# A decoder kernel on one core: the fetch of each expert's weights moves to another place in the attention passes

## The chip, the core and the metric

The kernel runs on one core of a Trainium2 chip. The metric is the time of the whole program on the device in microseconds. TensorE (PE) multiplies matrices and transposes; VectorE (DVE), ScalarE (ACT) and GpSimd (POOL) do the elementwise work; SyncE (SP) here only issues transfers (DMAs). "The scores", "the maxima" and so on below are names of steps of this kernel.

## The reference

The input is 8 sequences of 256 tokens with 128 features, with a context of the same shape. Two layers follow each other:

```python
x = x + _L0_attn_ref(_layernorm(x), ...)            # 16 heads of 8, one shared key and value head
x = x + _L0_xattn_ref(_layernorm(x), ctx, ctx, ...) # 16 heads, keys and values from the context, biases
x = x + _L0_ffn_ref(_layernorm(x), ...)             # 8 experts, 128 -> 512 -> 128, the best 2 per token
x = x + _L1_attn_ref(_layernorm(x), ...)            # attention across the batch, and a dynamic convolution
x = x + _L1_xattn_ref(_layernorm(x), ctx, ...)      # 16 heads, context, relative bias
x = x + _L1_ffn_ref(_layernorm(x), ...)             # 8 gated experts, 128 -> 2 x 256 -> 128, the nearest 1
```

An attention is, for each of the 16 heads, `softmax(q @ k.T / sqrt(8)) @ v`. The softmax subtracts the row maximum.

## The kernel before

Five phases follow each other: `self_cross` (both attentions of layer 0: 16 units, a unit being one sequence in one attention), `ffn0`, `across`, `relative` (the second attention of layer 1: 8 units) and `ffn1`. The change is in the code that `self_cross` and `relative` share, `attention_phase`.

Each of these two is a pipeline over passes (`t` in `attention_steps`), one unit entering per pass, with 16 places in a pass, one for each head (`h`). In pass t the row maxima of unit t are found (first 16 heads of maxima matmuls, L716, reduced by VectorE at L683), and the scores of unit t-1 are computed (L723), 7 places behind. `attention_steps` writes one list `STEPS` of steps; each engine walks through it and executes what is its own, in that order, and waits only on semaphores. So a step's place in a pass sets the order on each engine and not the time. `TICK` is the table of the steps in every pass: an entry is the place, the step's name, the distance of its unit from t, and a piece.

The way of a unit's data: q and k come out of a projection (`qk`); ScalarE writes them and their first bf16 part (`read_qk`, L578 with a bias and L581 without), GpSimd cuts the second and third part (`cut`, L491, L492, L494). SyncE spills the parts to `scratch` in DRAM, six transfers per unit (L464), and loads them back in the stacked layout that the matmuls need, four transfers into `stackQ` and `stackK` (`load`, L441 and L445) after all spills of that unit have landed. There are four stacks of each. In pass t the stacks of unit t+1 are loaded and, later in the pass, unit t+2 is spilled. The row maxima of a unit are negated, turned and written by two small transfers into `stackQ` as two more rows (`read_negm`, L481, 8 KB each): the scores matmuls of the unit wait for them. All of these transfers are issued by SyncE on one queue.

On the side, the attention phases bring in the weights of the eight experts of the next feed-forward phase: SyncE loads expert e into one of two buffers `raw` (`weights_in`, L477: 512 KB in `self_cross`, 384 KB in `relative`), and GpSimd splits it into high and low parts in four pieces (`weights`, L977, L980, L978, L980). In `self_cross` an expert is split over two passes, two pieces in each; in `relative` it is split in one pass. GpSimd also computes the inverse roots for the layer norms of the second attention (`root`, L80 to L85, in passes 5 to 12 of `self_cross`), between two pieces of the split. VectorE uses them in `norm` (L662). In `relative` all roots are computed at the start.

The load of an expert waits, on SyncE, until the expert before the last is split, since it takes its buffer:

```python
elif kind == "weights_in" and v % (n // E) == 0:
    e = v * E // n
    if e >= 2:
        sp.wait_ge(s_split, WEIGHT_PIECES * (e - 1))
    sp.dma_start(raw[e % 2][:, :], experts.dram[e, :, 0:experts.cols]).then_inc(s_raw[e % 2], 16)
```

n is 16 in `self_cross`, where only even v lead to a load, and 8 in `relative`, where each v does.

Of the kernel before, what the change touches and what calls it, by code (L numbers as in the profile page):

```python
# [67 lines left out]
def newton_rsqrt(pool, done, base, var, gain, eps, y, t, power):  # L68
# [38 lines left out]
    (4, "out", -3, 0),  # L107
    (5, "read_out", -3, 0),
    (6, "pv", -2, 2),
    (8, "pv", -2, 3),  # L110
    (8, "norm", 3, 0),
    (9, "weights", 0, 1),
# [5 lines left out]
    (13, "pv", -1, 0),  # L118
    (14, "v", 2, 0),
    (14, "read_v", 2, 0),  # L120
    (14, "weights_in", 1, 0),
    (15, "split", 0, 0),
    (15, "stat", 4, 0),
)
# [72 lines left out]
def attention_steps(n):  # L197

    out = []

    def add(kind, v, k=0):
        if 0 <= v < n:
            out.append((kind, v, k))

    add("stat", 0)  # L210
    add("root", 0)
    add("warm", 0, WARM_FIRST)
    for kind in ("norm", "xnt", "read_xnt", "qk"):
        add(kind, 0)
    add("warm", 0, WARM_SECOND)
    add("stat", 1)
    add("read_qk", 0)
    add("root", 1)
    for kind in ("v", "read_v", "clear"):
        add(kind, 0)  # L220
    add("warm", 0, WARM_THIRD)
    add("warm", 1, WARM_LOADS)
    for kind in ("load", "weights_in", "fload"):
        add(kind, 0)
    for t in range(n + 3):
        for h in range(H):
            m = H * (t - 1) + h - SCORES_LAG
            add("scores", m // H, m % H)
            add("max", t, h)
            out.append(("heads", t, h))  # L230
            if t == 0 and h < SCORES_LAG:
                add("warm", 2, WARM_MAXIMA)
            if t == 0:
                for at, kind, v in FIRST_TICK:
                    if at == h:
                        add(kind, v)
            for at, kind, dv, k in TICK:
                if at == h and (kind not in ("stat", "root") or t + dv >= B):
                    add(kind, t + dv, k)
                    if t + dv == n - 1 and (kind, k) in WARM_LAST:  # L240
                        add("warm", n - 1, WARM_LAST[kind, k])
            for dt, at, kind, v in LATE_WEIGHTS:
                if t == dt and at == h:
                    out.append((kind, v, 0))
            for dt, at, (kind, units) in DRAIN:
                if t == n + dt and at == h:
                    out.extend((kind, u, 0) for u in units)
    return out


def attention_phase(nc, name, x_all, ident, layers, ctxT, scratch, stackQ, stackK, Vp, experts, front, first_load=None):
# [11 lines left out]
    with ExitStack() as ctx:  # L263
# [98 lines left out]
        s_split = sem("s_split")  # L362

        STEPS = attention_steps(n)
        SPLITS = WEIGHT_PIECES * E // n

# [2075 lines left out]
```

## Time and profile before

| | us |
|---|---|
| median of 3 runs | 823.32 |
| lowest and highest of them | 819.88, 826.23 |
| the profiled execution | 825.6 |
| its span, first to last instruction | 823.9 |
| its TensorE busy | 661.7 |
| its VectorE busy | 573.3 |
| its ScalarE busy | 402.6 |
| its GpSimd busy | 419.0 |

The profile shows one execution. Times within it are counted from its first instruction. The `self_cross` phase reaches from there to about 280 us and `relative` from about 570 to 720 us. A granted clock of 1.00 of TensorE is 2.4 GHz. The busy time of a whole run is a mean over five phases with different limits; a change within the attention phases is read in their passes.

### The profile page before, as it was taken

The page shows a single profiled execution, that of the slowest core. Times are in us where ns is not written, and L with a number is a line of the kernel's source. Part 1 is how long each engine was busy: PE and PEld are TensorE (multiplying, and loading weights), DVE is VectorE, ACT ScalarE, POOL GpSimd, SP SyncE. Part 2 cuts the span into 40 slices and gives each one's busy share as a digit, 9 for nine tenths or more (in the row PEclk, how much of TensorE's full clock was granted, in tenths as well). Part 3 has the DMA queues.
Part 4 walks back from the last instruction along what each step waited for, and adds up shares of the span by engine and source line. Part 5 has one row for each costly group of instructions (what it writes and reads, how often), then busy time and mean ns, then how long its engine had stood idle before and what let it go on. Part 6 is the DMA issues. An engine that isn't in the chain of part 4 may idle for free. (4 is left out here: it accounts for less than half of the span.)

```text
span 823.9 us, 16400 instructions
## 1 busy us (share of the span) xinstructions
PE 661.7 (80%) x5609; PEld 423.0 (51%) x5622; DVE 573.3 (70%) x1258; ACT 402.6 (49%) x870; POOL 419.0 (51%) x522
## 2 busy tenths in 40 slices
PE   7799989889989886999940857667799989787962
PEld 5345444344444475888840526666444444366751
DVE  5779889789877446545436779895589988635653
ACT  2258778678767402555520440101148877435430
POOL 5524435535540236777744439832545542344774
PEclk9869999999989887999985997879969999778996
DMA  7443435544450020111132000001565550010114
GB/s 181 125 114 96 116 88 122 132 110 114 111 141 3 1 53 18 56 53 53 53 106 53 24 1 0 1 1 38 136 169 138 140 152 24 1 53 21 53 53 125
DMA packets 73302, 62.37 MB, mean 76 GB/s; under 512 B 9766, under 2 KB 65126, under 8 KB 73094
## 3 DMA queue, kind: packets, MB, share of 16 engines
q1 hardware_dynamic: 69254, 53.19, 25.0%
q0 software_dynamic: 3968, 8.13, 3.2%
q8 instruction: 48, 0.79, 0.4%
q14 instruction: 32, 0.26, 0.1%
HBM read 34.69 MB, written 26.18 MB: 74 GB/s over the span
## 5 line engine op out<-in xcount | busy, mean ns | idle before, releaser
L683 DVE TENSOR_REDUCE self_cross_mx<-self_cross_maxP 128x2 f32<-128x512 f32 x256 | 162.9, 685 | 33.9 <-PE self_cross_maxP L716 32.9
L609 ACT ACTIVATE self_cross_prob<-self_cross_scoresP 128x512 f32<-128x512 f32 x256 | 142.9, 597 | 62.0 <-PE self_cross_scoresP L723 59.5
L716 PE MATMUL self_cross_maxP<-stackK,stackQ 54*128 54x256 bf16 x512 | 96.3, 291 | 10.1 <-DVE self_cross_mx L683 8.4
L723 PE MATMUL self_cross_scoresP<-stackQ,stackK 56*128 56x256 bf16 x512 | 92.0, 289 | 12.7 <-DMA stackQ<-self_cross_mparts 9.5
L683 DVE TENSOR_REDUCE relative_mx<-relative_maxP 128x2 f32<-128x512 f32 x128 | 81.8, 685 | 20.3 <-PE relative_maxP L716 19.8
L609 ACT ACTIVATE relative_prob<-relative_scoresP 128x512 f32<-128x512 f32 x128 | 71.5, 597 | 32.3 <-PE relative_scoresP L723 31.6
L830 PE MATMUL self_cross_outP<-self_cross_prob,Vp 128*32 128x256 f32 x1024 | 75.8, 418 | 0.0
L1380 POOL DMA_INDIRECT result_rows<-ffn_y,ffn_put x62 | 61.0, 984 | 21.8 <-issue 14.9
L1375 POOL DMA_INDIRECT ffn_front_xn<-token_rows,ffn_take x62 | 60.1, 969 | 23.5 <-issue 17.7
L1606 DVE TENSOR_TENSOR ffn_hlo<-ffn_hTP,ffn_hhi 128x512 fp32r<-128x512 f32 (+1 forms) x62 | 36.6, 590 | 46.8 <-ACT ffn_hhi L1463 46.8
L716 PEld LDWEIGHTS self_cross_maxP<-stackK,stackQ 54*128 54x128 bf16 x512 | 35.4, 97 | 62.0 <-DVE self_cross_mx L683 36.8
L491 POOL TENSOR_TENSOR self_cross_parts<-self_cross_qk,self_cross_parts 128x512 bf16<-128x512 f32 x15 | 17.3, 1155 | 81.6 <-ACT self_cross_parts L578 38.2
L1744 PE MATMUL ffn_yP<-experts_down,ffn_hhi 128*128 x202 | 55.5, 346 | 0.7 <-DVE ffn_hlo L1606 0.6
L716 PE MATMUL relative_maxP<-stackK,stackQ 54*128 54x256 bf16 x256 | 48.0, 291 | 4.5 <-DMA stackK<-part_scratch 3.0
L723 PE MATMUL relative_scoresP<-stackQ,stackK 56*128 56x256 bf16 x256 | 45.1, 287 | 6.3 <-ACT relative_prob L609 3.0
L1745 PE MATMUL ffn_yP<-experts_down,ffn_hlo 128*128 x202 | 45.1, 223 | 0.0
L723 PEld LDWEIGHTS self_cross_scoresP<-stackQ,stackK 56*128 56x128 bf16 x512 | 31.8, 97 | 24.6 <-DMA stackQ<-self_cross_mparts 11.2
L830 PEld LDWEIGHTS self_cross_outP<-self_cross_prob,Vp 128*32 128x32 f32 x1024 | 28.2, 115 | 27.9 <-issue 17.2
L1744 PEld LDWEIGHTS ffn_yP<-experts_down,ffn_hhi 128*128 128x128 f32 x202 | 38.4, 190 | 1.4 <-issue 1.4
L1745 PEld LDWEIGHTS ffn_yP<-experts_down,ffn_hlo 128*128 128x128 f32 x202 | 39.1, 193 | 0.0
L1990 POOL TENSOR_TENSOR across_cproduct<-across_vS,across_taps 128x1024 f32<-128x1024 f32 x16 | 33.8, 2134 | 5.9 <-PE across_convP L2331 5.7
L830 PE MATMUL relative_outP<-relative_prob,Vp 128*32 128x256 f32 x512 | 36.3, 404 | 0.0
(356 smaller groups left out, 1574.9 us busy)
## 6 DMA issues: line engine op xcount, KB each, us to landing
stackQ<-part_scratch SPq DMA_DIRECT2D x48, 192.0 KB, 3.3
part_scratch<-self_cross_parts SPq DMA_DIRECT2D x32, 192.0 KB, 2.4
stackK<-part_scratch SPq DMA_DIRECT2D x32, 192.0 KB, 4.9
part_scratch<-self_cross_parts SPq DMA_DIRECT2D x32, 128.0 KB, 2.1
self_cross_raw<-experts SPq DMA_DIRECT2D x8, 512.0 KB, 4.0
ffn_late<-result_rows SPq DMA_DIRECT2D x12, 256.0 KB, 4.0
part_scratch<-relative_parts SPq DMA_DIRECT2D x16, 192.0 KB, 2.4
relative_raw<-experts SPq DMA_DIRECT2D x8, 384.0 KB, 3.8
```

Source lines behind the costliest of these rows:

```text
L491: eng.tensor_tensor(parts[:, 1, :, :], qk32[:, :, :], parts[:, 0, :, :], ALU.subtract).then_inc(s_part, 1)
L609: act.activation(prob[q % 2][:, group_at(k), :, :].rearrange("p b c -> p (b c)"), scoresP[m % SBANKS][:, :, :].rearrange("p b c -> p (b c) ...
L683: dve.tensor_reduce(mx[v % 2][:, :, at:at + 1], maxP[m % MBANKS][:, :, :], AX.X, ALU.max).then_inc(s_max, 1)
L716: return pe.matmul(maxP[m % MBANKS][:, c, :], stackQ[v % STACKS][rows, h % HH, c * P:(c + 1) * P], stackK[v % STACKS][rows, keys_of(v, h), ...
L723: return pe.matmul(scoresP[m % SBANKS][:, c, :], stackK[v % STACKS][rows, keys_of(v, h), c * P:(c + 1) * P], stackQ[v % STACKS][rows, h % ...
L830: ins = pe.matmul(outP[32 * g:32 * g + 32, k // 2, :], Vp[v % VBUFS][:, c, at:at + VW], prob[k % 2][:, g, c, :], start=(not second and c = ...
L1375: pool.indirect_dma_start(xg[i % GATHERS], None, xtab, bass.IndirectOffsetOnAxis(ap=take[:, i:i + 1], axis=0)).then_inc(s_gather[i % GATHE ...
L1380: pool.indirect_dma_start(ytab, bass.IndirectOffsetOnAxis(ap=put[:, i:i + 1], axis=0), y[i % YBUFS][:, :], None)\
L1606: dve.tensor_tensor(hlo[i % 2][:, :], hTP[i % 2][:, 0:n_down * P], hhi[i % 2][:, :].bitcast(F32), ALU.subtract)\
L1744: pe.matmul(dst[:, 0:2 * P], hhi[i % 2][:, cols], both, start=(k == 0), stop=False, skip_group_check=True)
L1745: ins = pe.matmul(dst[:, 0:P], hlo[i % 2][:, cols], hi, start=False, stop=(gated and k == n_down - 1), skip_group_check=True)
L1990: pool.tensor_tensor(cproduct[m % 2][:, :, :].rearrange("p s (h d) -> p s h d", d=HD), vS[:, :, half, :].rearrange("p s (h d) -> p s h d", ...
```

## The change

The entry `weights_in` of the table of passes moves from place 14 (its unit one ahead of t) to place 7 (two ahead), and the load of v = 1 is added at the start, which is a load only in `relative`; in `self_cross`, v = 1 is odd and does nothing.

```diff
--- before.py
+++ after.py
@@ -107,6 +107,7 @@
     (4, "out", -3, 0),
     (5, "read_out", -3, 0),
     (6, "pv", -2, 2),
+    (7, "weights_in", 2, 0),
     (8, "pv", -2, 3),
     (8, "norm", 3, 0),
     (9, "weights", 0, 1),
@@ -118,7 +119,6 @@
     (13, "pv", -1, 0),
     (14, "v", 2, 0),
     (14, "read_v", 2, 0),
-    (14, "weights_in", 1, 0),
     (15, "split", 0, 0),
     (15, "stat", 4, 0),
 )
@@ -222,6 +222,7 @@
     add("warm", 1, WARM_LOADS)
     for kind in ("load", "weights_in", "fload"):
         add(kind, 0)
+    add("weights_in", 1)
     for t in range(n + 3):
         for h in range(H):
             m = H * (t - 1) + h - SCORES_LAG
```

On SyncE this is how it stands. A row names the transfer, its target and source (with the number of the buffer) and its shape; `self_cross_raw` is the buffer of the experts' weights, `mparts` are the negated maxima, `part_scratch<-self_cross_parts` are the spills.

First place: SyncE, `self_cross`, from the spills at the end of pass 5 to the first spill of pass 6, before and then now.

```order
L464 DMA part_scratch<-self_cross_parts1 128x3x256 x2
L464 DMA part_scratch<-self_cross_parts1 128x2x256 x2
L464 DMA part_scratch<-self_cross_parts1 128x256 x2
L477 DMA self_cross_raw1<-experts0 128x1024
L481 DMA stackQ1<-self_cross_mparts 2x8x256 x2
L441 DMA stackQ3<-part_scratch 48x2048
L445 DMA stackK3<-part_scratch 48x256
L441 DMA stackQ3<-part_scratch 48x2048
L445 DMA stackK3<-part_scratch 48x256
L464 DMA part_scratch<-self_cross_parts0 128x3x256 x2
```

```order
L465 DMA part_scratch<-self_cross_parts1 128x3x256 x2
L465 DMA part_scratch<-self_cross_parts1 128x2x256 x2
L465 DMA part_scratch<-self_cross_parts1 128x256 x2
L482 DMA stackQ1<-self_cross_mparts 2x8x256 x2
L442 DMA stackQ3<-part_scratch 48x2048
L446 DMA stackK3<-part_scratch 48x256
L442 DMA stackQ3<-part_scratch 48x2048
L446 DMA stackK3<-part_scratch 48x256
L478 DMA self_cross_raw0<-experts0 128x1024
L465 DMA part_scratch<-self_cross_parts0 128x3x256 x2
```

The load of `raw1` (expert 3), ahead of the rows of the maxima, has gone to pass 4; behind the stack loads there stands now the load of `raw0` (expert 4), which came at the end of pass 7.

Second place: SyncE, `self_cross`, pass 0 and the start of pass 1: stack loads of unit 1, spills of unit 2, the first rows of maxima.

```order
L441 DMA stackQ1<-part_scratch 48x2048
L445 DMA stackK1<-part_scratch 48x256
L441 DMA stackQ1<-part_scratch 48x2048
L445 DMA stackK1<-part_scratch 48x256
L464 DMA part_scratch<-self_cross_parts0 128x3x256 x2
L464 DMA part_scratch<-self_cross_parts0 128x2x256 x2
L464 DMA part_scratch<-self_cross_parts0 128x256 x2
L481 DMA stackQ0<-self_cross_mparts 2x8x256 x2
```

```order
L442 DMA stackQ1<-part_scratch 48x2048
L446 DMA stackK1<-part_scratch 48x256
L442 DMA stackQ1<-part_scratch 48x2048
L446 DMA stackK1<-part_scratch 48x256
L478 DMA self_cross_raw1<-experts0 128x1024
L465 DMA part_scratch<-self_cross_parts0 128x3x256 x2
L465 DMA part_scratch<-self_cross_parts0 128x2x256 x2
L465 DMA part_scratch<-self_cross_parts0 128x256 x2
L482 DMA stackQ0<-self_cross_mparts 2x8x256 x2
```

The load of expert 1 is now between the stack loads and the spills; before, it came in pass 1, behind the spills of unit 3.

Third place: SyncE, `relative`, from the spills at the end of pass 1 to the spills of pass 2.

```order
L464 DMA part_scratch<-relative_parts1 128x3x256 x2
L464 DMA part_scratch<-relative_parts1 128x2x256 x2
L464 DMA part_scratch<-relative_parts1 128x256 x2
L477 DMA relative_raw0<-experts1 128x768
L481 DMA stackQ1<-relative_mparts 2x8x256 x2
L441 DMA stackQ3<-part_scratch 48x2048
L445 DMA stackK3<-part_scratch 48x2048
L441 DMA stackQ3<-part_scratch 48x2048
L445 DMA stackK3<-part_scratch 48x2048
L464 DMA part_scratch<-relative_parts0 128x3x256 x2
L464 DMA part_scratch<-relative_parts0 128x2x256 x2
L464 DMA part_scratch<-relative_parts0 128x256 x2
```

```order
L465 DMA part_scratch<-relative_parts1 128x3x256 x2
L465 DMA part_scratch<-relative_parts1 128x2x256 x2
L465 DMA part_scratch<-relative_parts1 128x256 x2
L482 DMA stackQ1<-relative_mparts 2x8x256 x2
L442 DMA stackQ3<-part_scratch 48x2048
L446 DMA stackK3<-part_scratch 48x2048
L442 DMA stackQ3<-part_scratch 48x2048
L446 DMA stackK3<-part_scratch 48x2048
L478 DMA relative_raw0<-experts1 128x768
L465 DMA part_scratch<-relative_parts0 128x3x256 x2
L465 DMA part_scratch<-relative_parts0 128x2x256 x2
L465 DMA part_scratch<-relative_parts0 128x256 x2
```

Here too the load has gone from between the spills and the rows of the maxima to between the stack loads and the next spills, and it is the load of the next expert but one.

## Rows read from the trace of the kernel before

**Rows 1.** Stretches, passes 4, 6, 12; sum with 8, 10: start:end, length, busy, clock, DMA.
```profile
80.90:97.61 16.71, 15.13 (x160) 7.62 (x156) 13.69 (x29) 11.20 (x24) 6.47 (x6) 0.90 0.43 119
110.94:127.66 16.72, 13.32 (x153) 6.61 (x151) 13.78 (x30) 11.70 (x26) 7.45 (x12) 1.00 0.41 117
...
204.48:220.72 16.24, 14.08 (x146) 6.86 (x144) 13.14 (x26) 11.17 (x25) 7.46 (x13) 0.89 0.48 120
sum 86.62, PE 72.08 PEld 35.37 DVE 68.98 ACT 58.71 POOL 41.06; mean PE 14.42 PEld 7.07 DVE 13.80 ACT 11.74 POOL 8.21
```

**Rows 2.** Stretches, passes 5, 7 and 11; busy are PE, PEld, DVE, ACT, POOL.
```profile
97.61:110.94 13.33, 13.07 (x154) 6.79 (x152) 12.77 (x30) 11.40 (x25) 7.41 (x12) 1.00 0.30 84
127.66:140.95 13.29, 12.80 (x152) 6.58 (x151) 12.64 (x30) 11.58 (x26) 8.12 (x13) 1.00 0.51 121
...
191.19:204.48 13.29, 12.81 (x153) 6.57 (x151) 12.65 (x30) 11.41 (x25) 6.36 (x11) 1.00 0.49 114
```

**Rows 3.** Waits of PE, whole run: us in total, times, longest.
```profile
PE self_cross_scoresP L723 <- DMA stackQ<-self_cross_mparts: 9.5, 6, 2.1
...
PE self_cross_maxP L716 <- DVE self_cross_mx L683: 8.4, 15, 2.0
...
PE relative_scoresP L723 <- DMA stackQ<-relative_mparts: 2.8, 4, 1.2
```

**Rows 4.** Timeline of SP's issues, passes 6 and 7: start, length.
```profile
112.25 0.43 SPq L477 DMA_DIRECT2D self_cross_raw<-experts  x1
112.72 1.06 SPq L481 DMA_DIRECT2D stackQ<-self_cross_mparts  x2
...
130.20 0.32 SPq L441 DMA_DIRECT2D stackQ<-part_scratch  x1
...
131.50 0.42 SPq L445 DMA_DIRECT2D stackK<-part_scratch  x1
...
137.82 4.40 SPq L464 DMA_DIRECT2D part_scratch<-self_cross_parts  x6
```

**Rows 5.** Timeline of PE, pass 6; in brackets idle time before and what ended it.
```profile
116.94 0.40 PE L723 MATMUL self_cross_scoresP<-stackQ,stackK 56*128 56x256 bf16 x4 [1.68 <-DMA stackQ<-self_cross_mparts]
...
121.93 0.28 PE L716 MATMUL self_cross_maxP<-stackK,stackQ 54*128 54x256 bf16 x1 [1.45 <-DVE self_cross_mx L683]
```

**Rows 6.** Timeline of POOL, splits of passes 6 and 7.
```profile
116.39 1.04 POOL L977 TENSOR_TENSOR experts_up_hi<-self_cross_raw,self_cross_one 128x512 fp32r<-128x512 f32 x1 [5.03 <-DMA self_cross_raw<-experts]
...
119.66 1.26 POOL L980 TENSOR_TENSOR experts_up_lo<-self_cross_raw,experts_up_hi 128x512 fp32r<-128x512 f32 x1
...
132.01 1.29 POOL L980 TENSOR_TENSOR experts_down<-self_cross_raw,experts_down 128x512 fp32r<-128x512 f32 x1
```

**Rows 7.** Timeline of DVE, the normalisations of passes 6 and 7.
```profile
119.62 1.65 DVE L662 TENSOR_SCALAR self_cross_xn<-x_all,self_cross_mv,self_cross_rstd 128x128 f32<-128x128 f32 x2 [1.34 <-POOL self_cross_rstd L85]
...
133.34 0.60 DVE L662 TENSOR_SCALAR self_cross_xn<-x_all,self_cross_mv,self_cross_rstd 128x128 f32<-128x128 f32 x2
```

**Rows 8.** Stretches, passes 13 and 14 of `self_cross`.
```profile
220.72:233.71 12.99, 12.79 (x154) 6.65 (x150) 11.73 (x23) 11.35 (x25) 6.45 (x7) 1.00 0.52 124
233.71:250.22 16.51, 13.95 (x136) 6.32 (x136) 11.46 (x22) 9.49 (x19) 6.36 (x6) 0.79 0.41 104
```

**Rows 9.** Timelines of SP and of PE at the start of pass 1.
```profile
40.55 1.23 SPq L481 DMA_DIRECT2D stackQ<-self_cross_mparts  x2
...
43.03 0.39 PE L723 MATMUL self_cross_scoresP<-stackQ,stackK 56*128 56x256 bf16 x1
```

**Rows 10.** Stretches, passes 3 to 6 of `relative`: pass 3 and the sum.
```profile
628.79:641.96 13.17, 12.72 (x148) 6.60 (x150) 12.78 (x25) 11.05 (x23) 6.03 (x8) 1.00 0.51 136
...
sum 55.34, PE 50.69 PEld 25.47 DVE 50.20 ACT 43.27 POOL 26.01; mean PE 12.67 PEld 6.37 DVE 12.55 ACT 10.82 POOL 6.50
```

**Rows 11.** The page's DMA issues: count, KB each, median us from issue to landing.
```profile
stackK<-part_scratch SPq DMA_DIRECT2D x32, 192.0 KB, 4.9
...
self_cross_raw<-experts SPq DMA_DIRECT2D x8, 512.0 KB, 4.0
```

## The prediction

> **What bounds the kernel now.** Three views were read in this order. First the stretches of the attention phases, cut at the first row maximum of each of the 16 passes of the first attention phase (passes 0 to 15) and of the 8 of the second. The reader is to compare neighbours. Passes 5, 7, 9 and 11 last 13.33 us and three times 13.29 us, all at a granted TensorE clock of 1.00, which is 2.4 GHz [rows 2]. Passes 4, 6, 8, 10 and 12 do the same kind of work and last 86.62 us together, 17.3 us on average, with the clock at 0.90 in pass 4 and 0.89 in pass 12 [rows 1]. A fast pass is full: TensorE is busy 12.80 of 13.29 us and VectorE 12.64 [rows 2], so 13.3 us is close to what these two need and no fix of a transfer will take a pass far below it. What distinguishes the slow passes is that an expert's weights are fetched ahead of them, which happens in every second pass here, and in every pass of the second phase.
>
> Second, the waits of TensorE. The largest one inside the phases is the scores' wait for the transfer of the negated maxima into the query stack: 9.5 us in six waits in the first phase and 2.8 us in the second; the maxima waiting for VectorE come next with 8.4 us [rows 3]. Third, the timelines of four engines around pass 6, which show how one transfer makes both waits. SyncE issues the weights (512 KB) at 112.25 us and the maxima rows (8 KB each) at 112.72 [rows 4], on the same queue. The scores that need those rows start at 116.94, 4.22 us after that issue, after 1.68 us of an idle TensorE [rows 5]. Where no weights stand ahead, in pass 1, the rows are issued at 40.55 and the scores start at 43.03: 2.48 us [rows 9]. So the weights add 1.7 us to the landing of rows that stand on the path. The weights also hold GpSimd: it idles 5.03 us for them, splits the first piece at 116.39 and only then computes the roots of the next normalisation [rows 6]. VectorE waits 1.34 us for those roots, and its two normalisations then take 1.65 us, where they take 0.60 us in pass 7 [rows 7]; GpSimd's next split started at 119.66, at the same time [rows 6]. TensorE pays for that in turn: 1.45 us of waiting for VectorE at 121.93 [rows 5]. 1.68 and 1.45 make 3.13 of the 3.43 us by which pass 6 (16.72) is longer than pass 7 (13.29). In pass 4, which has no roots, one of the six waits for the rows (1.6 us on average) and a clock of 0.90 over 16.71 us (1.67 us lost) make 3.3 of 3.42 [rows 1, 3]. Both come from the same transfer, since the clock of the passes without it is 1.00.
>
> **What the change does.** No instruction is added or removed: eight loads of each phase stand elsewhere in SyncE's program. In the first phase load e stood behind the spills at the end of pass 2e-1; now it follows the stack loads of pass 2e-2, ahead of that pass's spills. The rows of the maxima then follow spills only, as in the odd passes before. Term by term:
>
> (a) Passes 4, 6, 8, 10 and 12 should look like their odd neighbours, which have the same matmuls, reductions and stack loads and no weights ahead of the maxima rows: 86.62 - 5 x 13.29 = 20.2 us gained [rows 1, 2]. The 0.43 us of issue on SyncE moves too and is nothing: it idles in mid-pass.
>
> (b) Pass 14 (16.51 us) against pass 13 (12.99): 3.5 us [rows 8]. Pass 14 has less to do than 13, so that more could come back; but TensorE arrives sooner, and part of its wait for the maxima rows would stay. I take 3.5 with 2.5 to 4.3 as ends. Pass 2 has the same weights ahead but no wait of TensorE for the maxima rows, and I count nothing.
>
> (c) The second phase. Its passes 3 to 6 take 55.34 us; four times pass 3 (13.17) is 52.68, so 2.7 us [rows 10], and the 2.8 us of waits for the maxima rows [rows 3] say the same. Ends 1 and 4: no norm roots are computed inside this phase, so that the second half of pass 6's loss above does not exist there.
>
> (d) A cost at the start. In pass 0 the load of expert 1 now stands between the stack loads for pass 1 and the spills for pass 2, with the first rows of maxima behind these. Those rows are needed the moment they land: the scores start 2.48 us after their issue [rows 9]. A 512 KB load lands 4.0 us after its issue [rows 11]; 1.5 us more than 2.48, and this is what it can add to what stands behind it. I take 1.5 us lost, between 0 (the spills are issued over more than 4 us and may let the queue catch up) and the whole 4.0. In the second phase expert 1's weights stood ahead of the maxima rows in that place before, and expert 2's do now: no difference. Its first two loads are now issued together at the start, ahead of nothing that is late.
>
> (e) The new neighbours in mid-pass. In pass 7 the stack loads are issued from 130.20 us on, the last at 131.50, and the spills from 137.82 over 4.40 us [rows 4]. The stack loads land a median of 4.9 us after their issue and the weights 4.0 [rows 11]. Wholly one after the other these end at 131.50 + 0.42 + 4.9 + 4.0 = 140.8 us: 3.0 us after the first spill is issued, and 1.4 before the last issue of spills ends at 142.2. Only the end of the spills matters, since the next stack loads and the maxima rows follow there; and the stack loads, landed by 136.8, have 4.1 us before the next pass at 140.95. Cost: nothing, with a backlog as the other end (rival 3).
>
> (f) The added wait. In the second phase the load of expert e stands behind a wait for the split of expert e-2, which now belongs to the pass just begun. Behind this wait stand all of the next spills. GpSimd, no longer waiting for weights, splits right after its cut, and SyncE first has the landing of the spills and four stack issues to go through. Nothing is lost, and in the first phase that split ended a pass before.
>
> (g) VectorE and GpSimd. The fetch in time moves GpSimd's roots and splits forward. In pass 7, where the weights were already there, the second split starts at 132.01 and lasts 1.29 us, to 133.30; the normalisations begin at 133.34 and take 0.60 us [rows 6, 7]. That is 0.04 us of air, and every pass from 5 to 12 would now be laid out like this one. Pass 7 is 13.29 us with it, so I take no cost; if they meet, VectorE loses up to 1.65 - 0.60 = 1.05 us in 8 passes, 8.4 us.
> The Trainium skill speaks of this: SBUF — State Buffer, section "SBUF: two separate sides", says that GpSimd and some VectorE instructions take one shared pair of ports as a lock for the whole instruction, and that the loser blocks fully. The rows with 1.65 against 0.60 us fit a lock. By that rule a nearer split could cost time at each meeting, against what this change gives.
>
> **Sum.** 20.2 + 3.5 + 2.7 - 1.5 = 24.9 us. The profiled execution took 825.6 us, 1.7 us around its span of 823.9 included; it lies 2.3 us above the median of 823.32. That makes 800.7 us for such an execution and 798.4 by the median; I say 800.
>
> **Rivals.**
> (1) The fast passes are fast because slow ones stand between them, with queues refilled during the stall; with no stall VectorE (12.64 of 13.29) or its meetings with GpSimd set the pace. For it: the air of 0.04 us, and the seldom idle VectorE. Against: pass 3 of the second phase takes 13.17 us between passes with stalls of their own of a fraction of a us. At 0.5 to 1.05 us in each of 12 passes, 6 to 12.6 us go: 807 to 813 us.
> (2) The waits for the landing go and nothing else: the lower clock and VectorE's lateness have another cause, which stays. Gain 9.5 + 2.8 less 1.5 us: 10.8, so about 813 us. Against it: the odd passes have neither.
> (3) Slower: the weights in mid-pass push the spills back, and the maxima rows behind them. The place is the moment at which these rows are issued, directly behind the last spill. If the queue carried the two halves of the stack loads (4.9 us each) and the weights (4.0) strictly in turn, it would be done 13.8 us after 130.20, at 144.0, 6.2 us after the first spill's issue; of such a backlog some would be left when the rows of maxima come, as 1.7 us is left of the weights now. From 24.9 / 12 = 2.1 us a pass on, in twelve passes, the gain is gone; at 3 us a pass 36 us are lost against the sum, about 837 us. Against it: two stack loads issued 0.9 us apart share a median of 4.9 us, so they do overlap, and the spills leave gaps between their issues.
> (4) The change does not do what it says, since the issue is held by another wait: no difference, 823 us. The order of SyncE's program shows the load moved, and GpSimd's rows show its buffer free in time.
> (5) More than the sum: pass 2 and the last passes at full clock, a shorter pass 14, nothing lost at the start: 3 to 6 us more, about 795 us.
>
> **Chances.** The forecast (797 to 805 us) 0.58; rival 1 0.17; rival 2 0.07; rival 3 0.03; rival 4 0.02; rival 5 0.13. A range from 793 to 811 us leaves out rivals 2 to 4 and part of 1, some 0.17. A measurement of this kernel tells 1%, some 8 us, from no change. Faster than 815 us: 0.93; within 1%: 0.04; slower: 0.03.
>
> **What would show it.** In the changed profile the weights are issued right behind stack loads; the scores' wait for the maxima rows is below 2 us in all; passes 4 to 12 last 13.2 to 13.5 us each, odd and even alike, at a clock of 1.00; GpSimd idles for the weights once at most; the first scores of all, in pass 1, start 3 to 5 us after their rows' issue. The forecast is wrong if even passes stay above 14 us (then look at VectorE's 1.65 us normalisations), or if TensorE waits for the query or key stack at a pass's start.

## The result and the profile after

The changed kernel takes 791.67 us (median of 4 runs, 788.79 to 794.98) against 823.38 us (819.88 to 826.23) before: a ratio of 0.9618, 95% interval 0.9563 to 0.9673, 31.7 us less. The forecast was 800 us with a range from 793 to 811; the median lies 1.3 us below the range. The profiled execution has a span of 788.8 us; before it was 823.9. A second pair of profiles, below, differs by 24.8 us, so the difference of one pair is uncertain by some us.

The passes of `self_cross`, cut in the same way (start:end, length, busy PE, PEld, DVE, ACT, POOL, clock, DMA): passes 4, 6 and 12 and the sum with 8 and 10, which answers to [rows 1]; passes 7 and 9 [rows 2]; passes 13 and 14 [rows 8]; pass 4 of `relative` and the sum of its passes 3 to 6 [rows 10].

```profile
79.73:92.95 13.22, 13.22 (x160) 6.89 (x156) 12.68 (x28) 11.19 (x24) 6.42 (x6) 1.00 0.55 151
106.45:119.74 13.29, 12.82 (x153) 6.58 (x151) 12.64 (x30) 11.58 (x26) 7.41 (x12) 1.00 0.54 148
...
186.93:199.54 12.61, 12.13 (x146) 6.37 (x144) 12.00 (x25) 11.18 (x25) 7.44 (x13) 1.00 0.66 154
sum 65.70, PE 63.79 PEld 33.02 DVE 62.61 ACT 57.10 POOL 37.52; mean PE 12.76 PEld 6.60 DVE 12.52 ACT 11.42 POOL 7.50
...
119.74:133.02 13.28, 12.80 (x152) 6.58 (x150) 12.63 (x29) 11.56 (x26) 8.12 (x13) 1.00 0.51 121
146.31:160.35 14.04, 13.19 (x152) 6.68 (x150) 12.83 (x29) 11.57 (x26) 8.10 (x13) 1.00 0.49 115
...
199.54:212.53 12.99, 12.79 (x154) 6.65 (x150) 11.73 (x23) 11.35 (x25) 6.45 (x7) 1.00 0.53 124
212.53:225.26 12.73, 11.29 (x136) 5.44 (x136) 11.37 (x22) 9.50 (x19) 6.32 (x6) 1.00 0.43 93
...
611.14:623.71 12.57, 12.57 (x152) 6.60 (x153) 11.94 (x25) 11.06 (x23) 7.05 (x8) 1.00 0.70 160
...
sum 49.64, PE 48.65 PEld 25.18 DVE 46.71 ACT 42.69 POOL 29.37; mean PE 12.16 PEld 6.29 DVE 11.68 ACT 10.67 POOL 7.34
```

The five slow passes went from 86.62 to 65.70 us and pass 14 from 16.51 to 12.73. All stand at a clock of 1.00. In pass 4 of `relative` TensorE is busy from end to end: 12.57 of 12.57 us. Passes 3 to 6 there went from 55.34 to 49.64 us, more than twice what was forecast.

TensorE's waits (total, times, longest), answering to [rows 3]:

```profile
PE relative_maxP L717 <- DMA stackK<-part_scratch: 3.5, 2, 2.4
PE self_cross_maxP L717 <- DVE self_cross_mx L684: 3.3, 13, 0.4
...
PE self_cross_scoresP L724 <- DMA stackQ<-self_cross_mparts: 0.9, 2, 0.5
PE relative_scoresP L724 <- DMA stackQ<-relative_mparts: 0.3, 1, 0.3
```

The waits for the maxima rows fell from 9.5 and 2.8 us to 0.9 and 0.3, those for VectorE from 8.4 to 3.3. The wait for the key stack in pass 1 of `relative` grew, from 1.2 to 2.4 us (first line). Around pass 6 the engines' rows (start, busy time, what ran) now read as follows, answering to [rows 4 to 7]. SyncE's queue:

```profile
107.75 1.06 SPq L482 DMA_DIRECT2D stackQ<-self_cross_mparts  x2
...
110.75 0.42 SPq L478 DMA_DIRECT2D self_cross_raw<-experts  x1
116.61 4.39 SPq L465 DMA_DIRECT2D part_scratch<-self_cross_parts  x6
```

TensorE at the start of the pass:

```profile
110.38 0.28 PE L724 MATMUL self_cross_scoresP<-stackQ,stackK 56*128 56x256 bf16 x1
```

GpSimd, the two halves of a split:

```profile
106.83 1.03 POOL L978 TENSOR_TENSOR experts_up_hi<-self_cross_raw,self_cross_one 128x512 fp32r<-128x512 f32 x1
...
110.10 1.27 POOL L981 TENSOR_TENSOR experts_up_lo<-self_cross_raw,experts_up_hi 128x512 fp32r<-128x512 f32 x1
```

VectorE's normalisations:

```profile
112.13 0.60 DVE L663 TENSOR_SCALAR self_cross_xn<-x_all,self_cross_mv,self_cross_rstd 128x128 f32<-128x128 f32 x2
```

The rows are issued at 107.75 us with only spills ahead. The scores start 2.63 us later with no idle time before them, so the landing took at most that; it was 4.22 us before. The weights follow the stack loads, 5.9 us ahead of the next spills. GpSimd splits without a wait in brackets, ends its second split at 111.37, and VectorE's two normalisations, 0.76 us later, take 0.60 us.

At the start, answering to [rows 9], first SyncE's queue and then TensorE's first scores:

```profile
34.04 0.42 SPq L478 DMA_DIRECT2D self_cross_raw<-experts  x1
34.57 3.95 SPq L465 DMA_DIRECT2D part_scratch<-self_cross_parts  x6
39.59 1.23 SPq L482 DMA_DIRECT2D stackQ<-self_cross_mparts  x2
```

```profile
42.05 0.39 PE L724 MATMUL self_cross_scoresP<-stackQ,stackK 56*128 56x256 bf16 x1
```

The weights stand ahead of the spills there, and the scores still start 2.46 us after their rows' issue.

### The profile page after: what moved, and what is told of

Read it like the earlier page. It is cut to its first block and busy times, and to the rows that moved or that the text cites. A ratio compares the mean times of both kernels' runs of the same rounds, so it can differ in the third digit from the quotient of the medians.

```text
span 788.8 us, 16413 instructions
## 1 busy us (share of the span) xinstructions
PE 648.8 (82%) x5622; PEld 419.0 (53%) x5622; DVE 563.4 (71%) x1258; ACT 399.8 (51%) x870; POOL 418.4 (53%) x522
## 5 line engine op out<-in xcount | busy, mean ns | idle before, releaser
L717 PE MATMUL self_cross_maxP<-stackK,stackQ 54*128 54x256 bf16 x512 | 91.7, 283 | 5.6 <-DVE self_cross_mx L684 3.3
L724 PE MATMUL self_cross_scoresP<-stackQ,stackK 56*128 56x256 bf16 x512 | 89.8, 282 | 4.3 <-ACT self_cross_prob L610 3.0
L1376 POOL DMA_INDIRECT ffn_front_xn<-token_rows,ffn_take x62 | 60.0, 969 | 23.5 <-issue 17.4
L831 PE MATMUL self_cross_outP<-self_cross_prob,Vp 128*32 128x256 f32 x1024 | 71.9, 400 | 0.0
L831 PEld LDWEIGHTS self_cross_outP<-self_cross_prob,Vp 128*32 128x32 f32 x1024 | 27.4, 112 | 26.1 <-issue 14.8
```

Of the source, the lines that this page charges most:

```text
L717: return pe.matmul(maxP[m % MBANKS][:, c, :], stackQ[v % STACKS][rows, h % HH, c * P:(c + 1) * P], stackK[v % STACKS][rows, keys_of(v, h), ...
L724: return pe.matmul(scoresP[m % SBANKS][:, c, :], stackK[v % STACKS][rows, keys_of(v, h), c * P:(c + 1) * P], stackQ[v % STACKS][rows, h % ...
L831: ins = pe.matmul(outP[32 * g:32 * g + 32, k // 2, :], Vp[v % VBUFS][:, c, at:at + VW], prob[k % 2][:, g, c, :], start=(not second and c = ...
L1376: pool.indirect_dma_start(xg[i % GATHERS], None, xtab, bass.IndirectOffsetOnAxis(ap=take[:, i:i + 1], axis=0)).then_inc(s_gather[i % GATHE ...
```

## The experiments

Phase lengths below run from the first row maximum of a phase to its last; the kernel before has 240.6 us in `self_cross` and 112.5 in `relative`, the changed one 215.2 and 105.7. "Even passes" are 4, 6, 8, 10 and 12 of `self_cross`. Where a diff says `n == 16`, `self_cross` is meant, with `n == 8` `relative`.

**Each phase alone.** From the kernel before: the table's entry is replaced by lines in `attention_steps`; `self_only` is shown, `relative_only` has 8 for 16 in all three places.

```diff
-    (14, "weights_in", 1, 0),
...
+    if n == 16:
+        add("weights_in", 1)
...
+            if h == (7 if n == 16 else 14):
+                add("weights_in", t + (2 if n == 16 else 1))
```

> The weights are fetched early in the first attention phase alone; the second is as before. If the gain is made of passes, from the first row maximum to the last the first phase should take 215 us (240.6 before, 215.2 with the whole change) and the second 112.5 as before: about 25 us less than before, a ratio of 0.970. If part of the gain came from elsewhere (the stretch between the phases was 3.4 us shorter in the profile of the changed kernel), the phases would not account for it, and the ratio would be 0.965 or lower.

Measured: 798.53 us, ratio 0.9706 (0.9665 to 0.9748); `self_cross` 216.3 us, `relative` 115.0.

> The weights are fetched early in the second attention phase alone. The prediction gave this phase 2.7 us; the profile of the changed kernel shows 6.8 (112.5 to 105.7). If these belong to the change, the ratio is 0.992 and the phase takes 105.7 us with its passes 3 to 5 at 12.6; if they were borrowed from the first phase or from the run, the phase takes 109 or more and the ratio is 0.996 or above.

Measured: 814.84 us, ratio 0.9931 (0.9893 to 0.9970); `self_cross` 235.0 us, `relative` 106.7, its passes 3 to 5 at 12.57, 12.56 and 12.56. The parts, 2.94% and 0.69%, add up to 3.6% of the 3.8%. The 0.69% is not far above the 0.4% by which two equal programs differ below; that the second phase's gain is its own rests on its passes.

**Rows first, weights right behind them.** From the kernel before: the landing is mended, but GpSimd has its weights later still.

```diff
-    (14, "weights_in", 1, 0),
...
+            if h == 1 and t >= 1:
+                add("weights_in", t)
```

> The weights are issued directly behind the rows of the maxima instead of directly ahead of them, so the rows land first, but GpSimd gets the weights 1 to 2 us later than before. Theory: late weights cost in three ways, the landing of the rows, the late roots, and the splits that meet VectorE's normalisations. Then only the first goes: scores wait for no rows, but normalisations still take 1.5 us and more, slow passes of the first phase last 14.5 to 16.5 us and passes 3 to 5 of the second about 13: 8 to 16 us less than before, a ratio of 0.98 to 0.99. Rival: the late landing is all there is, and GpSimd's lateness only follows; then this order gives nearly the whole gain, a ratio of 0.962 to 0.966.

Measured: 820.64 us, ratio 0.9988 (0.9946 to 1.0030): no gain at all, less than either theory. The passes say why. Here are 4, 6, the sum of the even ones, and 14:

```profile
79.75:92.93 13.18, 13.18 (x160) 6.84 (x156) 12.67 (x28) 11.19 (x24) 6.47 (x6) 1.00 0.53 151
106.27:127.18 20.91, 15.00 (x153) 7.16 (x151) 14.66 (x29) 12.38 (x27) 9.50 (x14) 0.84 0.33 93
...
sum 96.08, PE 72.52 PEld 35.17 DVE 70.80 ACT 60.50 POOL 46.51; mean PE 14.50 PEld 7.03 DVE 14.16 ACT 12.10 POOL 9.30
...
241.97:255.08 13.11, 11.81 (x144) 5.55 (x140) 11.89 (x23) 9.56 (x19) 6.38 (x6) 1.00 0.55 131
```

VectorE's wait for the roots (total, times, longest), and the one of pass 6 in its timeline:

```profile
DVE self_cross_xn L663 <- POOL self_cross_rstd L85: 19.0, 5, 4.6
```

```profile
116.24 1.64 DVE L663 TENSOR_SCALAR self_cross_xn<-x_all,self_cross_mv,self_cross_rstd 128x128 f32<-128x128 f32 x2 [4.20 <-POOL self_cross_rstd L85]
```

Passes 4 and 14, which compute no roots, are mended (13.18 and 13.11 us for 16.71 and 16.51). Passes 6, 8, 10 and 12 are worse, 20 to 21 us, since the weights come later for GpSimd, and the roots stand behind them: VectorE waits 4.20 us where it waited 1.34 [rows 7]. So there are two costs, and each is large.

`relative`, without roots, takes 107.2 us, and passes 2 to 6 of it 64.8 (68.9 before, 62.6 in the changed kernel). Here two things are mended at once: the rows land in time, and the splits now start so late that they miss the normalisations. What stays is a third meeting. The late splits push GpSimd's cuts onto VectorE's two steps on the maxima (L689 and L691). In pass 4:

```profile
647.65 0.59 DVE L663 TENSOR_SCALAR relative_xn<-x_all,relative_mv,relative_rstd 128x128 f32<-128x128 f32 x2
...
653.98 0.93 DVE L689 TENSOR_SCALAR relative_mcut<-relative_mx 128x32 bf16<-128x32 f32 x1
```

```profile
653.72 1.16 POOL L493 TENSOR_TENSOR relative_r<-relative_qk,relative_parts 128x512 f32<-128x512 f32 x1
```

The step L689 takes 0.35 us at that place in the changed kernel. Passes 3 and 4 last 13.28 us each, not 12.55 and 12.57, and TensorE waits for these steps (1.2 us in three waits) where it has no such wait in the changed kernel. This is read from the trace; no run takes this meeting away alone.

**Roots ahead of the split.** The other half alone, on the kernel before: GpSimd no longer holds the roots behind the weights.

```diff
+    (2, "root", 3, 0),
     (2, "weights", 0, 0),
...
-    (3, "root", 3, 0),
```

> The kernel before, with the loads where they were, but on GpSimd the roots of a pass stand ahead of the split that waits for the weights. Theory: of the loss in passes 6, 8, 10 and 12 (69.9 us together before) the roots' lateness is one part and the rows' landing another. VectorE then waits for no roots, the rows still land behind the weights, and these passes become like pass 4, 16.3 to 16.7 us each: 3 to 5 us gained, a ratio of 0.995. If the roots were the cause of the whole loss in these passes, they would fall to 13.3 us and the ratio to 0.980.

Measured: 815.27 us, ratio 0.9940 (0.9900 to 0.9980), 5.3 us less: about what was expected. In the profile `self_cross` takes 230.2 us, 10.3 less than in the first profile of the kernel before, as passes 6, 10 and 12 take 15.2, 14.8 and 14.0 us at a full clock, not 16.5. But two more profiles with the first phase as before, `before_again` and `relative_only`, have 237.1 and 235.0 us there, so the roots are worth 5 to 10 us. In `relative`, which this edit leaves as it was, pass 5 alone took 17.4 us at a clock of 0.90.

**Both halves, with the weights as late as ever.** The kernel before with the two edits above together:

```diff
+    (2, "root", 3, 0),
     (2, "weights", 0, 0),
...
-    (3, "root", 3, 0),
...
-    (14, "weights_in", 1, 0),
...
+            if h == 1 and t >= 1:
+                add("weights_in", t)
```

> The kernel before with both: the weights directly behind the rows of the maxima, and on GpSimd the roots ahead of the split. The weights are as late as before for GpSimd. Theory: landing and roots are the two large costs in the first phase, so its passes 4 to 12 take 13.2 to 13.5 us and the phase about 216 us; the second phase stays at 107 as in the run with the weights behind the rows; a ratio of 0.963 to 0.967, though no weights are early. If late splits alone cost much, the passes with them stay above 14 us and the ratio above 0.972.

Measured: 791.99 us, ratio 0.9681 (0.9625 to 0.9737). Its passes 4 and 6 and the sum of the even ones:

```profile
79.12:92.31 13.19, 13.19 (x160) 6.86 (x156) 12.67 (x28) 11.19 (x24) 6.47 (x6) 1.00 0.55 151
105.65:118.95 13.30, 12.83 (x153) 6.58 (x151) 12.65 (x30) 11.58 (x26) 7.47 (x12) 1.00 0.52 136
...
sum 65.71, PE 63.77 PEld 32.96 DVE 62.61 ACT 57.12 POOL 37.80; mean PE 12.75 PEld 6.59 DVE 12.52 ACT 11.42 POOL 7.56
```

GpSimd's wait for the weights of `relative` (total, times, longest):

```profile
POOL experts_up_hi L978 <- DMA relative_raw<-experts: 44.4, 7, 7.2
```

The even passes have the changed kernel's 65.70 us and pass 14 12.7, though GpSimd idles for the weights longer than ever (44.4 us in `relative`; 29.8 before). Late weights as such cost nothing in the first phase; what they stood in front of did. In `relative` (108.5 us) 2.8 us stay, with the steps on the maxima beside GpSimd's cuts again (0.80 us for L689 in pass 4).

**The landing alone, from the other side.** The changed kernel with a second, unread load of 512 KB (384 KB in `relative`) in the old place.

```diff
+            if h == 14:
+                add("junk_in", t + 1)
...
+                    sp.dma_start(junk[:, :], experts.dram[e, :, 0:experts.cols]).then_inc(s_junk, 16)
```

> The changed kernel with a second load of the same expert's weights, into a buffer that nobody reads, in the old place between the spills and the rows of the maxima. GpSimd has its weights on time; only the landing of the rows is late again. Theory: passes 4, 6, 8, 10, 12 and 14 of the first phase go back to about 16 us by this alone (1.6 us of waiting and a lower clock), the second phase to 109 to 111 us: 17 to 23 us lost again, a ratio of 0.983 to 0.99. Rival: the landing is a small part, 1.6 us a pass without an effect on the clock, and 10 us are lost, a ratio of 0.974.

Measured: 819.27 us, ratio 0.9984 (0.9943 to 1.0026). Passes 4 and 8, the even sum and pass 14:

```profile
78.83:93.82 14.99, 13.54 (x160) 6.91 (x156) 12.86 (x28) 11.19 (x24) 6.41 (x6) 1.00 0.59 168
...
135.41:152.46 17.05, 14.77 (x152) 7.29 (x150) 12.82 (x29) 11.57 (x26) 8.09 (x13) 0.90 0.61 156
...
sum 76.28, PE 67.20 PEld 34.01 DVE 63.51 ACT 57.08 POOL 37.40; mean PE 13.44 PEld 6.80 DVE 12.70 ACT 11.42 POOL 7.48
...
221.32:239.45 18.13, 15.31 (x136) 6.68 (x136) 11.47 (x23) 9.50 (x19) 6.31 (x6) 0.72 0.40 95
```

TensorE's waits for the rows, in both phases:

```profile
PE self_cross_scoresP L735 <- DMA stackQ<-self_cross_mparts: 11.4, 7, 2.6
PE relative_scoresP L735 <- DMA stackQ<-relative_mparts: 5.3, 4, 2.4
```

`self_cross` takes 230.3 us, 15.1 more than without it, and the even passes 76.28, as with the roots ahead (76.34). These are two routes to one state, with the roots in time and the landing late. Over the profiles of this study the first phase took 235.0 to 240.6 us as it was before, 230.2 and 230.3 in that state, and 214.0 to 218.3 with both mended: the landing is 12 to 16 us of the gain, the roots 5 to 10. `relative` lost 12.3 us, among them a pass 5 of 18.1 us at a clock of 0.81; that is more than the old place ever cost there, probably because the transfer now comes on top of the early one; no run separates the two.

**Splits that meet the normalisations.** From the changed kernel, in `relative` alone: GpSimd begins the splits of a pass only after seven of its maxima.

```diff
+                    if k == 0 and not first_load:
+                        pool.wait_ge(s_max, H * v + 7)
```

> The changed kernel, but in the second phase GpSimd begins the splits of a pass only when seven maxima of it are reduced, so that they meet VectorE's normalisations. Weights and rows are on time. Theory: the normalisations take 1.5 to 1.9 us instead of 0.68 in passes 1 to 4, passes 3 and 4 last 13.0 to 13.3 us instead of 12.56, and the phase 108 instead of 105.7: 2 to 3 us lost, a ratio of 0.964. If the meeting costs nothing, since TensorE sets the pace, the phase stays at 105.7.

Measured: 794.23 us, ratio 0.9708 (0.9654 to 0.9762); `relative` 109.0 us, 3.3 more. Its pass 4:

```profile
615.14:629.26 14.12, 12.80 (x150) 6.50 (x150) 13.96 (x24) 11.63 (x24) 7.04 (x8) 1.00 0.56 136
```

VectorE around and in that pass:

```profile
614.11 1.10 DVE L693 SCALAR_TENSOR_TENSOR relative_mcut<-relative_mx,relative_mcut 128x32 bf16<-128x32 f32 x1
...
619.20 1.90 DVE L686 TENSOR_REDUCE relative_mx<-relative_maxP 128x2 f32<-128x512 f32 x3
621.02 1.99 DVE L665 TENSOR_SCALAR relative_xn<-x_all,relative_mv,relative_rstd 128x128 f32<-128x128 f32 x2
```

GpSimd in the same stretch:

```profile
614.01 1.16 POOL L495 TENSOR_TENSOR relative_parts<-relative_r,relative_parts 128x512 bf16<-128x512 f32 x1
619.97 1.04 POOL L980 TENSOR_TENSOR experts_up_hi<-relative_raw,relative_one 128x512 fp32r<-128x512 f32 x1 [4.80 <-DVE relative_mx L686]
621.09 1.27 POOL L983 TENSOR_TENSOR experts_up_lo<-relative_raw,experts_up_hi 128x512 fp32r<-128x512 f32 x1
```

The pass is 1.55 us longer than 12.57 with every transfer on time. VectorE's normalisations take 1.99 us beside a split; its step on the maxima (L693) takes 1.10 us beside GpSimd's last cut, where it took 0.19 in the changed kernel. Its reductions from PSUM stay as they are: the three from 619.20 us on, beside the split at 619.97, take 0.63 us each. Where this wait moved the splits, it moved what follows on GpSimd too, so that both meetings belong to the price. Pass 3 is longer by as much (14.21 us for 12.55), pass 2 is not (13.00 in both), and passes 5 and 6, without normalisations, keep theirs.

**The load out of pass 0.** From the changed kernel: that load is placed in pass 1 behind the stack loads.

```diff
-    (7, "weights_in", 2, 0),
...
+            if h == 7 and t == 1:
+                add("weights_in", 2)
+            if h == 7 and t >= 1:
+                add("weights_in", t + 2)
```

> As the changed kernel, but the load that it puts into pass 0 of each phase comes in pass 1, behind the stack loads there. The prediction counted 1.5 us lost for it in the first phase. Theory now: the queue catches up and nothing is lost there, so the first phase stays at 215.2 us; in the second phase TensorE's wait for the key stack in pass 1 (2.4 us in the changed kernel, 1.2 before) falls to 1.2, so the whole is about 1 us faster than the changed kernel. Rival, the prediction: 1.5 us more come back in the first phase too.

Measured: 791.46 us, ratio 0.9611 (0.9564 to 0.9658); `self_cross` 216.0 us, `relative` 107.9. Nothing came back in the first phase, against the prediction; nor did the second gain, where pass 1, which now has two loads in it, waits 1.7 us for the key stack and the first two passes took 34.2 us (31.0 in the changed kernel). Those two passes vary from 30.4 to 34.3 us over the profiles of this study, so the expected 1 us cannot be seen; whether it exists is open.

**Second profiles, and the best of both.** `mix` has the order of the two halves in `self_cross` and the early weights in `relative`.

```diff
+    (2, "root", 3, 0),
     (2, "weights", 0, 0),
...
-    (3, "root", 3, 0),
...
-    (14, "weights_in", 1, 0),
...
+    if n == 8:
+        add("weights_in", 1)
...
+            if n == 16 and h == 1 and t >= 1:
+                add("weights_in", t)
+            if n == 8 and h == 7:
+                add("weights_in", t + 2)
```

> The kernel before, a second profile. It tells how far a profile differs from the next one of the same program. If the 3.4 us between the phases are the run's, that stretch (last maximum of the first phase to first of the second) differs from 320.9 us by as much. In the other runs that left the second phase as it was, its passes 2 to 6 took 71.4 and 73.0 us against 68.9 in the first profile, so 69 to 73 are expected here, and 240 to 242 for the first phase.

> The changed kernel, a second profile, for the same purpose: 215 us for the first phase, 61 to 63 for passes 2 to 6 of the second (62.6 in the first profile), and a ratio of 0.96 to 0.966.

> The best of both: in the first phase the weights directly behind the rows of the maxima and the roots ahead of the splits (214.0 us there), in the second the early weights of the changed kernel (105.7). If these add up, 1 to 2 us less than the changed kernel, which is at the edge of what three rounds tell. If the early weights of the first phase were worth something beyond the landing and the roots, it is slower than the changed kernel.

Measured, beside the same runs of the kernel before (821.57 us): 819.73 us, ratio 0.9963 (0.9935 to 0.9990), for the kernel before under its second name; 792.96 us, 0.9639 (0.9596 to 0.9682), for the changed one; 793.21 us, 0.9640 (0.9596 to 0.9684), for the mix. The first of these is a difference of 0.4% between equal programs: intervals here are a little too narrow. The mix is no faster. Between the phases the second profiles took 318.2 us (before) and 318.4 (changed), where the first took 320.9 and 317.3: those 3.6 us of the first pair belong to the runs. Passes 2 to 6 of `relative` took 69.2 and 62.6 us, as in the first profiles (68.9 and 62.6); passes 0 to 3 of `self_cross` 57.6 and 60.4 (59.2 and 57.7 in the first).

Much of the difference between the two pairs lies in pass 0 of `self_cross`. Here it is in the kernel before, twice in the changed kernel and in the mix:

```profile
21.66:39.59 17.93, 14.24 (x75) 6.64 (x73) 13.65 (x25) 5.08 (x10) 10.06 (x9) 0.83 0.44 131
...
22.07:38.63 16.56, 12.73 (x75) 6.27 (x73) 13.59 (x25) 5.08 (x10) 10.07 (x9) 0.89 0.53 149
...
21.73:44.06 22.33, 18.86 (x75) 8.94 (x73) 13.49 (x24) 5.08 (x10) 10.06 (x9) 0.50 0.41 114
...
22.19:44.52 22.33, 18.86 (x75) 8.95 (x73) 13.48 (x25) 5.08 (x10) 10.06 (x9) 0.52 0.34 97
```

One and the same program took 16.56 us there at a clock of 0.89 and 22.33 us at 0.50, and the mix, which has no load in that pass, took 22.33 us as well. So this is not the change. It makes the second pair's difference 6 us smaller than the first one's (17.93 to 16.56 there, 17.71 to 22.33 here), and what decides the clock in that pass was not found.

## Why the prediction was wrong

The direction, the mechanism and the largest term held. The size did not: 24.9 us were forecast and 31.7 measured (28.6 in the runs of the second profiles), outside the range on the fast side.

(a) **Held.** Even passes: 20.2 us forecast, 20.9 measured in the first pair and 19.2 in the second (84.90 to 65.68). The odd passes were the right model because TensorE and VectorE fill them, so they leave no room for a debt to the passes between; rival 1 falls, with 13.28 or 13.29 us in passes 6, 7, 8, 10 and 11, and 13.30 in all of 6 to 11 in the run with both halves. That the loss is landing plus roots, and the lower clock a consequence, is shown by the runs that mend one of them: 76.3 us with the roots in time, 65.7 with both. The decomposition of single passes was rougher than it looked. The 1.67 us that the text put down to the clock in pass 4 belong to that one execution: with the same code and a wait of 1.7 us pass 4 kept a clock of 1.00 in the second profile of the kernel before and took 15.21 us, and 14.97 in `relative_only`, where the first showed 16.71.

(b) **Held.** 3.5 forecast, 3.8 and 3.4 measured.

(c) **The failed step.** 2.7 us were forecast for the second phase, 6.3 came in its passes 2 to 6 in the first pair, 6.6 in the second, and 6.8 and 6.7 in the phase as a whole. Pass 3 of that phase was taken as a pass without the trouble, and it had the trouble: in `relative` every pass has weights ahead of it and splits in it, so the trace of before holds no clean one. The text said that the second half of the loss "does not exist there" since no roots are computed; the roots are absent, but the splits meet the normalisations all the same. The rows were there to be read, in pass 4 of `relative` in the kernel before (VectorE, then GpSimd):

```profile
648.65 1.80 DVE L662 TENSOR_SCALAR relative_xn<-x_all,relative_mv,relative_rstd 128x128 f32<-128x128 f32 x2
```

```profile
648.53 1.27 POOL L980 TENSOR_TENSOR experts_up_lo<-relative_raw,experts_up_hi 128x512 fp32r<-128x512 f32 x1
```

In passes 1 to 4 there the normalisations take 1.5 to 1.9 us, in the changed kernel 0.7. The clean pass is 12.57 us, not 13.17, which is 2.4 us over four passes; pass 6 fell below that, to 11.96, which adds 0.6, and so does pass 2, which was left out. With the weights directly behind the rows 4.2 of the 6.3 us come back: there the rows land in time and the normalisations are clear of the splits, and how the 4.2 divide between the two was not measured. The other 2.1 go, as far as the trace tells, with VectorE's steps on the maxima beside GpSimd's cuts.

(d) **Failed in size.** 1.5 us were charged to pass 0 and no loss shows there: the scores started 2.46 us after their rows' issue, and taking the load out of pass 0 changed nothing. The spills did land later (SyncE's next stack loads were issued at 41.30 us, 1.7 us after the rows, where it was 1.3), but they are issued over 4 us and the queue caught up before the rows came: the lower end that was named. The "no difference" for the second phase was not quite right either, as TensorE's wait for the key stack in its pass 1 grew from 1.2 to 2.4 us; the first two passes were no longer for it (31.0 us, 32.1 before). The error of (c) and (d) together, 3.6 + 1.5 us, accounts for 5.1 of the 6.8 us missed; the other runs of the same two kernels missed the forecast by 3.7 us only, so what is left is within the spread of such runs.

(e), (f) **Held.** Spills behind the weights cost nothing that shows. Pass 9 stands out with 14.04 us: its rows of maxima were issued 5.50 us after the first spill instead of some 4.45, and TensorE waited 0.4 us for them. But the mix, with no weights in mid-pass, has the same there (5.59 us from spill to rows, a pass of 13.96), and `self_only`, with them, has 13.30. Rival 3 has no trace.

(g) **Held for the change, with the sign misread.** The splits ended 0.76 us ahead of the normalisations in pass 6 and no pair of normalisations took longer than 0.69 us in any pass from 5 to 12. The meeting was priced there as a risk of the change only; in the second phase it was a cost of the kernel before that the change took away. The run with late splits gives its price, 1.55 us in a pass. The Trainium skill (SBUF — State Buffer, section "SBUF: two separate sides") has GpSimd and some VectorE instructions take one pair of ports as a lock. The trace fits: the normalisations grow to 1.99 us beside a split of 1.27 us, while the reductions out of PSUM beside the split ahead of it stay at 0.63 us.

Rival 2 (813 us) falls: the lower clock and VectorE's lateness went with the transfer. Rival 5, more than the sum at about 795 us, came nearest, though for a reason it did not name. With the upper ends of the terms, 20.2 + 4.3 + 4.0 us and nothing lost, the sum gives 795 us by the median, above the 791.67 measured: the end of (c), 4 us, was too low.

## What to carry to other kernels

Take the undisturbed stretch as a model only after its own waits and the durations of its instructions are seen to be clean; in a phase where every pass carries the same burden no pass is clean, and the model has to come from another phase or from the busy time of the bound engine. When a prefetch is late, look at what stands behind it, on its queue and on the engine that waits for it: here reordering two small neighbours (rows ahead of weights, roots ahead of splits) gave the same even passes, 65.7 us, as fetching a pass ahead, though it left 2.8 us in the second phase. And if two engines slow each other, an edit that moves one of them has a price or a gain even where it removes no wait.

## What the runs showed of the hardware

Two transfers of 8 KB issued 0.5 us behind one of 512 KB on the same queue let the scores start 4.22 us after their issue; with only spills ahead it was 2.6 and at the start 2.5, without an idle TensorE before them.

A short stall of TensorE costs more than its length when the granted clock falls: pass 14 with 2.6 us of waiting took 18.13 us at a clock of 0.72, and 12.73 us at 1.00 when it waited 0.5. In the same run passes 4, 6 and 10, with waits of 1.3 to 1.5 us, kept 1.00. Pass 4 of the kernel before was at 0.90 in one profile and at 1.00 in the next, with a wait of 1.6 and 1.7 us. Which stalls lose the clock was not settled.

A fp32 normalisation of 128x128 on VectorE takes 0.34 us alone; two of them took 1.5 to 2.0 us when GpSimd ran a 128x512 operation, and a small step on the maxima 1.10 us instead of 0.19. Reductions out of PSUM showed nothing of the kind.
